# Attention and gated FFN on one core: each head on its own 64 array rows, scores issued beside the other head's maxima

## What was changed

Head 0 of a pair now lies in partitions 0 to 63 and head 1 in 64 to 127; the free slots hold the plain operands (0) and the feature operands (1). A plain score is one product over 48 rows (50 with the maximum rows), a guided score is two, accumulated in one bank. In the score steps a maxima piece of one head is issued product by product in turn with a score part of the other head, each in its own bank; the order of pieces is changed to make such neighbours, and VectorE follows the same order. The two zero and one fills of `q_st` and `k_st` become one fill of `k_st`, the zero rows are no longer copied, and the row maxima are written by four transfers a pair, two on SyncE's queue and two on GpSimd's, instead of two on GpSimd's.

```diff
--- before.py
+++ after.py
@@ -41,10 +41,10 @@
     TPG = BANK // P
     SPL = 2 * NS
     assert KC == 2 and SPL == HD and HPC * HD == P and G == 2
-    BASE, FEAT = 0, 67
-    M_ROW, D_ROW = 65, FEAT + 3 * SPL
-    ZERO = 3 * HD
-    PLAIN, GUIDED = M_ROW, D_ROW
+    HEAD_ROWS = P // KC
+    SUM_ROWS = 3 * HD
+    MAX_ROW = SUM_ROWS
+    assert SPL == HD and MAX_ROW + 2 <= HEAD_ROWS
     NB = 3
     NP = 4
     PV_LAG = 2
@@ -84,9 +84,10 @@
     def row_items(p):
 
         groups = [range(TPG * g, TPG * (g + 1)) for g in range(G)] if p == 0 else [range(T)]
-        return [("max", p, hh, i, c, v, nv) for tiles in groups for hh in range(KC) for i in tiles
-                for c, piece in enumerate(row_pieces(i))
-                for v, nv in (((0, 2),) if max(piece[1], HALF) <= HALF else ((0, 1), (1, 1)))]
+        rows = ([(hh, i, c) for tiles in groups for hh in range(KC) for i in tiles for c in range(len(row_pieces(i)))]
+                if p == 0 else [(hh, i, c) for i in range(T) for c in range(len(row_pieces(i))) for hh in range(KC)])
+        return [("max", p, hh, i, c, v, nv) for hh, i, c in rows
+                for v, nv in (((0, 2),) if max(row_pieces(i)[c][1], HALF) <= HALF else ((0, 1), (1, 1)))]
 
 
     per_pair = len(row_items(0))
@@ -173,6 +174,27 @@
         if g == 0 and kt == 3 and p > 0:
             here.append(("turn_out", p - 1, 1))
     assert sent == len(stream) and turn_in <= 0
+
+    def per_part(s):
+
+        return 4 // len(parts[s])
+
+    def beside_other_head(s):
+
+        here, free = [], []
+        for it in at_step[s] + [None]:
+            if it is not None and it[0] == "max":
+                free.append(it)
+                continue
+            while free:
+                at = len(here) // per_part(s)
+                other = 1 - parts[s][at][0] if at < len(parts[s]) else free[0][2]
+                here.append(free.pop(next((n for n, m in enumerate(free) if m[2] == other), 0)))
+            if it is not None:
+                here.append(it)
+        return here
+
+    at_step = [beside_other_head(s) for s in range(len(steps))]
     after = [("turn_out", PAIRS - 1, 1)]
     vector_items = before + [it for here in at_step for it in here] + after
     ring = [it for it in vector_items if it[0] not in ("rows", "a", "d", "mul", "lo")]
@@ -212,7 +234,7 @@
         o_sb = sb("o_sb", [P, 2, BANK], F32)
         mpart = sb("mpart", [P, PIECES, T, KC, 2], F32)
         mdiff = sb("mdiff", [P, 2, KC, T], F32)
-        mrow = sb("mrow", [P, 2, 2, KC, T], F32)
+        mrow = sb("mrow", [P, 2, KC, 2, T], F32)
         m_t = sb("m_t", [64, 2, P], F32)
         rec = sb("rec", [P, 16], F32)
         rw = sb("rw", [P, 16], F32)
@@ -321,7 +343,7 @@
         st_loaded = [[sem(f"st_loaded{b}{hh}") for hh in range(2)] for b in range(NB)]
         base_in = [[sem(f"base_in{hf}{hh}") for hh in range(2)] for hf in range(2)]
         feat_in = [[sem(f"feat_in{hf}{hh}") for hh in range(2)] for hf in range(2)]
-        m_loaded = sem("m_loaded")
+        m_loaded = [sem(f"m_loaded{part}") for part in range(2)]
         ring_full, ring_free = sem("ring_full"), sem("ring_free")
         rows_ready = sem("rows_ready")
         s_full, exp_done = sem("s_full"), sem("exp_done")
@@ -359,7 +381,7 @@
 
         def loads(b, count):
 
-            return 16 * (13 * (count - 1) if b == 0 else 12 * count + (count - 1))
+            return 16 * 12 * (count - 1 if b == 0 else count)
 
         A_ACT, A_DVE = counted(A_USES, A_READ, "a"), counted(A_USES, A_READ, "d")
         F_ACT, F_DVE = counted(F_USES, F_READ, "a"), counted(F_USES, F_READ, "d")
@@ -384,16 +406,17 @@
 
             b, h = p % NB, 2 * p + hh
             c, r = h // HPC, HD * (h % HPC)
-            for dst, src, row in {"bq": ((q_st, base_hi[0], BASE), (q_st, base_hi[0], BASE + HD), (q_st, base_lo[0], BASE + 2 * HD)),
-                                  "bk": ((k_st, base_hi[1], BASE), (k_st, base_lo[1], BASE + HD), (k_st, base_hi[1], BASE + 2 * HD)),
-                                  "fq": ((q_st, feat_hi[0], FEAT), (q_st, feat_hi[0], FEAT + HD), (q_st, feat_lo[0], FEAT + 2 * HD)),
-                                  "fk": ((k_st, feat_hi[1], FEAT), (k_st, feat_lo[1], FEAT + HD), (k_st, feat_hi[1], FEAT + 2 * HD))}[part]:
-                queue.dma_start(dst[b][row:row + HD, hh, cols].bitcast(F32),
+            dst, srcs = {"bq": (q_st, (base_hi[0], base_hi[0], base_lo[0])), "bk": (k_st, (base_hi[1], base_lo[1], base_hi[1])),
+                         "fq": (q_st, (feat_hi[0], feat_hi[0], feat_lo[0])), "fk": (k_st, (feat_hi[1], feat_lo[1], feat_hi[1]))}[part]
+            for n, src in enumerate(srcs):
+                row = HEAD_ROWS * hh + HD * n
+                queue.dma_start(dst[b][row:row + HD, int(part[0] == "f"), cols].bitcast(F32),
                                 src[r:r + HD, c, cols].bitcast(F32)).then_inc(done, 16)
 
         def first_base(queue, w, hf):
 
-            queue.wait_ge(reused[0], 3)
+            if w == 1:
+                queue.wait_ge(reused[0], 1)
             queue.wait_ge(a_act, A_ACT[a_index[("proj", 0, w, hf)] + 1])
             queue.wait_ge(a_dve, A_DVE[a_index[("proj", 0, w, hf)] + 1])
             for hh in range(2):
@@ -406,6 +429,14 @@
                 queue.wait_ge(feat_h, f + 1)
                 queue.wait_ge(feat_l, f + 1)
                 stack(queue, 0, hh, ("fq", "fk")[w], feat_in[hf][hh], slice(hf * BANK, hf * BANK + BANK))
+
+        def maxima_rows(queue, p, part):
+
+            queue.wait_ge(ring_free, ring_at[("turn_max", p)] + 1)
+            for hh in range(KC):
+                row, first = HEAD_ROWS * hh + MAX_ROW, 2 * T * (KC * part + hh)
+                queue.dma_start(q_st[p % NB][row:row + 2, part, :].bitcast(F32),
+                                m_t[first:first + 2 * T, p % 2, :]).then_inc(m_loaded[part], 16)
 
         @block.sync
         def _(sp):
@@ -431,19 +462,18 @@
                 for hh in range(2):
                     for part in ("bq", "bk", "fq", "fk"):
                         stack(sp, p, hh, part, st_loaded[p % NB][hh])
-                    if p >= NB:
-                        b = p % NB
-                        sp.dma_start(q_st[b][M_ROW:M_ROW + 2, hh, :].bitcast(F32),
-                                     k_st[b][ZERO:ZERO + 2, hh, :].bitcast(F32)).then_inc(st_loaded[b][hh], 16)
 
 
             for w in range(2):
                 first_base(sp, w, 0)
             first_features(sp, 0)
             for p in range(1, NB):
-                sp.wait_ge(reused[p], 3)
+                sp.wait_ge(reused[p], 1)
                 whole(p)
+            maxima_rows(sp, 0, 0)
             for p in range(PAIRS):
+                if p + 1 < PAIRS:
+                    maxima_rows(sp, p + 1, 0)
                 if p + 3 < PAIRS:
 
                     sp.wait_ge(s_full, parts_by[SPP * (p + 1)])
@@ -471,10 +501,7 @@
         def _(pool):
             def constant_rows(b):
 
-                for n, (tile, rows, value) in enumerate(((q_st[b], slice(0, 128), 0.0), (k_st[b], slice(0, 64), 0.0),
-                                                         (k_st[b], slice(64, 128), 1.0))):
-                    pool.memset(tile[rows].bitcast(F32), value).then_inc(reused[b], 1)
-                    pool.wait_ge(reused[b], n + 1)
+                pool.memset(k_st[b][:].bitcast(F32), 1.0).then_inc(reused[b], 1)
 
             pool.memset(ident[:], 0.0).then_inc(consts, 1)
             pool.wait_ge(consts, 1)
@@ -565,10 +592,7 @@
 
             def maxima(p):
 
-                pool.wait_ge(ring_free, ring_at[("turn_max", p)] + 1)
-                for row, first in ((M_ROW, 0), (D_ROW, 32)):
-                    pool.dma_start(q_st[p % NB][row:row + 2, :, :].bitcast(F32),
-                                   m_t[first:first + 32, p % 2, :]).then_inc(m_loaded, 16)
+                maxima_rows(pool, p, 1)
 
             def blend_sum(p, g):
 
@@ -875,45 +899,67 @@
 
             seen = []
 
+            def products(v0, nv):
+
+                return [(v, part) for v in range(v0, v0 + nv) for part in range(v + 1)]
+
+            def product(bank, at, n, v, part, first, rows, stationary, moving):
+
+                return pe.matmul(ps[:, bank, at:at + n], stationary[rows, part, :][:, first[0]:first[0] + P],
+                                 moving[rows, part, :][:, first[1]:first[1] + n], start=(at == 0 and part == 0),
+                                 stop=(part == v), skip_group_check=True)
+
+            def ring_slot(r):
+
+                slot = ring_bank[r]
+                if latest(ring_bank, r, slot):
+                    pe.wait_ge(ring_free, latest(ring_bank, r, slot))
+                else:
+                    prior = latest(A_BANK, len(A_FIRST), slot) - 1
+                    bank_free(pe, A_USES, A_READ, A_ACT, A_DVE, a_act, a_dve, None, prior)
+                return slot
+
+            def maxima_bank(it):
+
+                _, p, hh, i, c, v0, nv = it
+                b = p % NB
```

(119 more changed lines are left out.)

## What the kernel has to compute

```python
scores = einsum('bhid,bhjd->bhij', q, k) / sqrt(hd)            # hd = 16
std_out = out_proj(softmax(where(mask, scores, neg)))
# splat features of q and k: 8 gaussians and 8 gaussian * tanh products per head, 16 in all
splat_attn = (einsum('bhin,bhjn->bhij', amp_b * qg, kg)
              + directional_strength * einsum('bhin,bhjn->bhij', amp_b * qg * qd, kg * kd))
gsa_scores = scores + position_sensitivity * splat_attn
gsa_out = out_proj(softmax(where(mask, gsa_scores, neg)))
attn = (1.0 - blend) * std_out + blend * gsa_out
x = layernorm(x + attn)
x = layernorm(x + ffn(x))    # silu(x Wg) * (x Wu), 2 of 4 kept by magnitude, times Wd
```

## Baseline

| what | value |
|---|---|
| median of 3 runs | 394.38 us (392.83 to 395.39) |
| profiled execution, its time | 393.2 us |
| profiled execution, its span | 391.4 us |
| TensorE busy | 370.4 us (95%) |
| TensorE weight loads busy | 253.5 us (65%) |
| VectorE busy | 302.5 us (77%) |
| ScalarE busy | 223.7 us (57%) |
| GpSimd busy | 128.2 us (33%) |
| chain that ended last | TensorE 70%, VectorE 20%, ScalarE 4%, GpSimd 3% |

### One profiled run, no edit

The page is one execution under the profiler, slowest core; times in us unless marked ns, Lnnn a source line. Parts: engine busy times, 40 slices in busy tenths (PEclk is TensorE's granted clock), DMA queues, the critical chain, the costliest instruction groups (busy, mean ns, idle before and its releaser), DMA issues.

```text
span 391.4 us, 6714 instructions
## 1 busy us (share of the span) xinstructions
PE 370.4 (95%) x2234; PEld 253.5 (65%) x2234; DVE 302.5 (77%) x898; ACT 223.7 (57%) x445; POOL 128.2 (33%) x176
## 2 busy tenths in 40 slices
PE   8998999999999999999999999999979999999995
PEld 8676577665665655665675664764435688888884
DVE  1878999987997997897897898895004468899945
ACT  3866344765765775685684784775776534443100
POOL 8577758203303304303302302284495210000000
PEclk9999999999999999999999999999999999999999
DMA  7052540541621530630540558000000000000003
GB/s 215 22 102 41 88 75 4 85 79 25 96 49 18 90 61 11 97 62 4 87 79 5 83 83 324 3 3 0 5 0 3 1 2 0 0 3 0 3 0 107
DMA packets 12907, 19.70 MB, mean 50 GB/s; under 512 B 5492, under 2 KB 8564, under 8 KB 12872
## 3 DMA queue, kind: packets, MB, share of 16 engines
q1 hardware_dynamic: 10328, 18.18, 23.2%
q0 software_dynamic: 1536, 1.07, 1.6%
q10 hardware_dynamic: 1008, 0.02, 0.2%
HBM read 5.26 MB, written 1.05 MB: 16 GB/s over the span
## 4 chain that ended last, share of the span: by engine, by line
PE 70%; DVE 20%; ACT 4%; POOL 3%; issue 2%; DVEq 0%; POOLq 0%; ACTq 0%
PE ps L946 16%; PE ps L972 13%; PE ps L910 12%; DVE ps L1280 11%; PE ps L873 7%; PE ps L775 5%; PE ps L776 5%; PE ps L777 5%; DVE mpart L1273 3%; PE ps L932 2%; DVE mpart L1280 2%; PE ps L783 1%; ACT pr L727 1%; PE ps L857 1%; POOL wu_lo L554 1%
## 5 line engine op out<-in xcount | busy, mean ns | idle before, releaser
L727 ACT ACTIVATE pr<-ps 128x512 f32<-128x512 f32 (+2 forms) x320 | 154.8, 571 | 75.8 <-PE ps L972 74.7
L1280 DVE CUSTOM_DVE_ANT_0 ps<-ps,causal 128x512 f32<-128x512 f32 (+3 forms) x256 | 144.9, 615 | 17.5 <-PE ps L910 16.6
L972 PE MATMUL ps<-q_st,k_st 67*128 67x512 f32 (+7 forms) x384 | 122.9, 364 | 0.3 <-ACT pr L727 0.3
L910 PE MATMUL ps<-k_st,q_st 65*128 65x512 f32 (+7 forms) x384 | 119.3, 364 | 3.3 <-DVE mpart L1280 2.9
L972 PEld LDWEIGHTS ps<-q_st,k_st 67*128 67x128 f32 (+1 forms) x384 | 68.0, 190 | 39.7 <-issue 20.1
L910 PEld LDWEIGHTS ps<-k_st,q_st 115*128 115x128 f32 (+1 forms) x384 | 67.4, 190 | 25.5 <-DVE mpart L1280 15.6
L946 PE MATMUL ps<-pr,vx 128*32 128x512 f32 (+3 forms) x768 | 73.1, 493 | 0.0
L563 POOL TENSOR_SCALAR_AFFINE_SELECT pr<-pr 128x512 f32<-128x512 f32 x64 | 40.8, 638 | 83.1 <-ACT pr L727 82.8
L1273 DVE TENSOR_REDUCE mpart<-ps 128x1 f32<-128x384 f32 (+2 forms) x96 | 54.9, 596 | 6.8 <-PE ps L910 6.7
L946 PEld LDWEIGHTS ps<-pr,vx 128*32 128x32 f32 x768 | 19.4, 109 | 29.4 <-issue 17.8
L1280 DVE DVE_READ_ACCUMULATOR2_ANT mpart<- 128x1 f32 x256 | 36.0, 140 | 0.0
(11 more groups left out here) (191 smaller groups left out, 491.9 us busy)
## 6 DMA issues: line engine op xcount, KB each, us to landing
q_st<-base_hiq SPq DMA_DIRECT2D x28, 64.0 KB
k_st<-base_hik SPq DMA_DIRECT2D x28, 64.0 KB
q_st<-feat_hiq SPq DMA_DIRECT2D x28, 64.0 KB
k_st<-feat_hik SPq DMA_DIRECT2D x28, 64.0 KB
x_sb<-_attn_hidden_states_dram SPq DMA_DIRECT2D x4, 256.0 KB, 5.5
raw<-in_L_ffn_w_gate_dram SPq DMA_DIRECT2D x1, 1024.0 KB, 4.8
raw<-in_L_ffn_w_up_dram SPq DMA_DIRECT2D x1, 1024.0 KB, 7.2
wd<-in_L_ffn_w_down_dram SPq DMA_DIRECT2D x1, 1024.0 KB, 9.2
```

Of the source, the lines that this page charges most:

```text
L727: act.activation(pr[:, s % NP, 2 * hh + vs[0]:2 * hh + vs[-1] + 1, d:BANK], src, ACT.Exp, scale=SCALE).then_inc(exp_done, 1)
L910: mm = pe.matmul(ps[:, slot, at:at + n], q_st[b][0:rows, hh, i * P:(i + 1) * P], k_st[b][0:rows, hh, first:first + n], start=(v == v0), st ...
L972: mm = pe.matmul(ps[:, bank, j * width:(j + 1) * width], k_st[b][0:rows, hh, kt * P:(kt + 1) * P], q_st[b][0:rows, hh, q:q + width], start ...
L1280: ins = dve.tensor_tensor_reduce(out=ps[:, slot, at:at + n], in0=ps[:, slot, at:at + n], in1=causal[:, BANK - n:BANK], scale=1.0, scalar=- ...
```

## Timing with the edit

Run time went up by 11.5%.

The changed kernel took 440.92 us (median of 4 runs, 436.61 to 443.82) against 394.06 us for the kernel before: the ratio is 1.115, with a 95% interval of 1.111 to 1.120. The profiled execution spans 437.7 us against 391.4, 46.3 us more, and its mean granted clock is 0.920 against 0.998.

A forecast was written before the change was run, and what follows sets the result against it. The prediction took TensorE to bound the pairs' steps, with VectorE capping the gain. Its sum: 394.4 - 12.6 (row halves at once) + 3 (opening) = 385 us, range 371 to 403.

The forecast's parts named there:

- the opening: Pair 0's maxima, head after head with no partner: 9,216 more columns, 4.3 us, of which about 3 should show.
- the gain that did not come: In the pairs' steps: row halves at once save 12.6 us over the seven pairs with maxima beside scores.
- TensorE sets the pace: In the pairs' steps: TensorE bounds, busy 39.15 and 38.58 of 40 us; VectorE caps the gain at about 23 us.
- the forecast 1.8: Score and maxima matmuls of a pair: 15.5 us with row halves at once instead of 17.3, 1.8 saved.
- The doubt: On TensorE: no row shows that row halves run at once; taken as likely.
- feared the weight loads: Score and maxima matmuls: 144 loads of 0.11 us, 15.6 us a pair unless they overlap; slower side 406 us, slower by over 1% 0.24.
- the second queue for the maxima: Row maxima transfers: together with fewer fills, the second queue gives below 1 us.

## Review

### Why the prediction was wrong

The prediction was 385 us (371 to 403): TensorE bounds the pairs' steps, running both row halves at once saves 12.6 us there, the opening loses 3. The kernel took 440.9 us.

**The main cause of the outcome.** TensorE ran at half clock for about 52 us of the steps of the pairs (the stretch with scores, exp and value matmuls), and it waited once for a transfer that stood behind 24 others. The steps took 264.6 us instead of 242.4, with a mean clock over the whole kernel of 0.920 instead of 0.998. That the rows that a product fills have to do with it one run shows: with the transfer sent ahead and every product over 64 rows instead of 48 or 50, same columns, same order, same 1.15 us gaps, four executions had clocks of 0.961 to 0.977 and took 409.0 to 415.1 us, where they had had 0.933 to 0.952 and 415.7 to 424.2 us. That the low clock itself costs time the same run shows: two pairs of the same work took 32.02 us with 3.4 us at half clock and 30.51 us without. By that rate (an estimate) the 55 us at half clock in the steps of the kernel with the transfer ahead, but 48 and 50 rows, cost about 24 us, and its steps lasted 23.8 us longer than before. The wait was 16.6 us; sending those two transfers ahead of the loads took the kernel from 440.9 to 422.9 us in the median. The third part is the opening: without that wait the steps still begin 7.0 us late (73.0 against 66.0 us). Of the 55.9 us between forecast and time, 12.6 us are the gain that did not come, 18.0 us the transfer and about 4 us the opening beyond the 3 us forecast; the 21 us left agree with the low clock.

**"TensorE sets the pace" was the step that failed first.** The forecast was that any work taken off TensorE, 1.8 us a pair, shortens the steps. It rested on TensorE being busy 39 of 40 us. That number holds the latency of matmuls in a pipeline, and says nothing of a partner that is just as full. ScalarE started 512-wide exps 0.48 us apart, back to back, before the change, and TensorE fed it one score part and one maxima piece every 0.48 us. The two were in balance in the wide steps, and at the change of pairs TensorE waited for VectorE. With 64-row products, in a stretch at whole clock, a pair took 30.52 us against 30.38 before and 30.76 with the new order of pieces alone, so the halves gave 0.25 us a pair of the forecast 1.8: in the wide steps the exps still started 0.48 us apart, and TensorE waited for a score bank. This bears out the Trainium skill, "TensorEngine Tiling (Array Packing)", PSUM Bottleneck: tiling speeds up TensorE and not the emptying of PSUM. The traces agree: the weight loads of the score and maxima products waited for ScalarE for 34.9 us with 64-row products, where it had been 12.1 us before.

**The doubt was put in the wrong place.** The prediction took it as unproven that row halves run at once, and feared the weight loads. The trace of the changed kernel shows pairs of products that start 0.01 us apart, the next pair 0.34 us and the one after 0.23 us later, loads and all. Issuing product by product was not even needed: with parts and pieces issued whole, in the same order, the kernel took 424.9 us against 422.9, within the scatter of either, and 261 maxima products started beside a score product against 267.

**The clock was not in the sum at all.** It had been 1.00 throughout, and the prediction carried that over without a reason; this is the step that cost most. Two things of the change pulled it down. One is the order of the pieces: the narrow ones of both heads now stand together behind the handling of the maxima, where VectorE works 128 columns in about 0.25 us and TensorE needs almost none, so TensorE idles 1.15 us instead of 0.41. Put alone into the kernel before, this order made the same gaps, cost 7.3 us and brought the clock to 0.977. The other is that a product now fills 48 to 50 rows instead of 65 to 117. With the old order in the new stacking the gaps were nearly gone (1.1 us in all instead of 6.9) and the clock was still 0.951. Neither alone explains the 0.933 to 0.952 of the kernel with the transfers ahead; a run for each shows that it moves the clock. That the idle time ahead of the transposes decides alone is refuted by a third run: spreading the narrow pieces nearly halved that idle time, and the clock was 0.907 to 0.938.

In the Trainium skill, "TensorE: Matmul & The Clock Gate", A second HAM failure mode: psum-queue depth-cycling, short idle times between groups of matmuls let the clock go back and forth. The traces agree with that much: with the transfers ahead, the clock fell to 0.50 and came back nine times in the steps, where TensorE never sat idle longer than 1.4 us. The rows that a product fills count as well, as the run with 64 rows shows.

**The queue was read past.** The prediction gave the second queue for the maxima "below 1 us" of gain. The diff shows the two transfers of pair 0 placed in SyncE's program after the loads of pairs 1 and 2; the loads of pair 2 wait for a fill that GpSimd makes only after the same maxima, and each of the 24 takes 0.6 us to issue. 24 x 0.6 = 14.4 us was there to be seen, as the loads took as long to issue in the kernel before.

**The opening was undersized.** The prediction took 4.3 us of added columns and let 3 show. The transpose of pair 0's maxima starts at 67.11 us instead of 60.83, 6.3 us later, which is more than all the added columns. TensorE was busy 38.70 of 40 us in the stretch from 20 to 60 us (37.23 before), and VectorE only 32.17 (35.41 before), so that VectorE now waited more for TensorE. Counted from each matmul's start to the next, the maxima products up to that transpose took 16.5 us instead of 13.4, one behind the other as they are all of one head at a time. The other 3.2 us, and the 0.7 us up to the first exp, were not taken apart.

**What stays open.** The low clock can have cost at most 28 us in the kernel with the transfers moved, and that kernel's steps lasted 23.8 us longer than before. How the low clock divides between the gap and the rows was not separated, as they act together. With 64 rows the clock still fell behind three of six such gaps, so the rows are not all of it. The balance with ScalarE was read in a wide step and not in every step of a pair. The kernel with 64 rows and an order that neither gaps nor loses partners was not tried.

### What to carry to other kernels

Before counting on a faster TensorE, lay its pace beside that of the engine that empties its banks: 0.48 us against 0.48 meant that next to no gain was left, whatever the busy share said. Splitting the array into halves lowers the rows that one product fills, and with short waits between engines that can cost the clock, which here was worth more than the overlap; filling the spare rows, so that each product took 64, gave 11 us back in the median (4 us against the fastest execution without them). When transfers move to another queue, read what stands ahead of them in that queue's program.

### What the runs showed of the hardware that was not expected

- Two products in different halves of the array's rows start within 0.01 us, their weight loads too, and the next two follow after 0.34 or 0.23 us at 512 columns.
- Behind six idle times of 1.15 us, one at each change of pairs, the granted clock fell to 0.50 six times with products over 48 and 50 rows, three times with products over 64, and once behind six of 1.05 to 1.18 us in the kernel before with the new order (65 to 117 rows).
- With products over 48 and 50 rows it also fell behind five of six idle times of 0.19 us.
- At half clock sixteen value matmuls took 3.64 us, against 1.92 us at whole clock.
- A transfer of 16 rows by 4 KB takes SyncE 0.6 us to issue, so that 24 of them hold up whatever stands behind them for 15 us.
